# One maximum instruction over two PSUM banks of score products, and the fourth product moved beside the third

**Profile.** One profiled execution on the slowest core, in us unless ns is written; L12 is line 12 of the kernel. 1 busy time (PEld: TensorE's weight loads), 2 busy tenths in 40 slices (PEclk: granted clock), 3 DMA queues, 4 the chain that ended last, 5 costly groups with the idle time before them and its releaser, 6 DMA issues.

```text
span 556.4 us, 10988 instructions
## 1 busy us (share of the span) xinstructions
PE 529.7 (95%) x2761; PEld 438.3 (79%) x2761; DVE 473.7 (85%) x830; ACT 411.3 (74%) x746; POOL 95.2 (17%) x114
## 2 busy tenths in 40 slices
PE   3389999999999999999999999999999999999996
PEld 3277888878988888888888888888888888888884
DVE  6677999996647999999999999999999999999983
ACT  2556888882216888888888888888888888888885
POOL 6243873002214833000000020000000110000000
PEclk9688999999999999999999999999999999999999
DMA  9967865564554665555555565555555655555600
GB/s 247 202 172 193 201 167 142 127 146 109 150 151 120 170 176 123 132 132 132 132 120 122 121 158 120 122 132 132 132 129 120 163 122 123 121 122 132 155 17 19
DMA packets 63861, 76.59 MB, mean 138 GB/s; under 512 B 8896, under 2 KB 36576, under 8 KB 63840
## 3 DMA queue, kind: packets, MB, share of 16 engines
q1 hardware_dynamic: 59584, 70.05, 53.4%
q0 software_dynamic: 1664, 4.20, 2.4%
q10 hardware_dynamic: 2592, 2.10, 1.5%
HBM read 11.29 MB, written 4.72 MB: 29 GB/s over the span
## 4 chain that ended last, share of the span: by engine, by line
PE 92%; DVE 3%; DMA 2%; ACTq 1%; issue 1%; ACT 1%; SPq 0%
PE M L1012 11%; PE SC L1025 11%; PE OUT L1040 11%; PE OUT L1039 11%; PE SC L1026 10%; PE OUT L1041 10%; PE OUT L1069 10%; PE OUT L1100 3%; PE OUT L1101 3%; PE OUT L1102 3%; PE OUT L1166 2%; PE M L1166 2%; PE M L1085 1%; DMA k_hl<-lo_made 1%; PE SC L1155 1%; PE SC L1157 1%
## 5 line engine op out<-in xcount | busy, mean ns | idle before, releaser
L821 DVE TENSOR_REDUCE negmax<-M 128x1 fp32r<-128x512 f32 x256 | 170.2, 685 | 37.4 <-PE M L1012 33.8
L666 ACT ACTIVATE probs<-SC 128x1024 f32<-128x1024 f32 x128 | 133.5, 1043 | 69.8 <-PE SC L1026 69.8
L830 DVE TENSOR_TENSOR p_lo<-probs,p_hi 128x1024 fp32r<-128x1024 f32 x128 | 155.2, 1213 | 2.0 <-ACT p_hi L675 1.9
L675 ACT ACTIVATE p_hi<-SC 128x1024 fp32r<-128x1024 f32 x128 | 134.1, 1048 | 0.0
L1012 PE MATMUL M<-k_hl,q_hh 128*128 128x512 f32 x256 | 98.3, 426 | 9.4 <-DMA k_hl<-lo_made 7.6
L1025 PE MATMUL SC<-q_hh,k_hl 128*128 128x512 f32 x256 | 101.6, 397 | 0.0
L1026 PE MATMUL SC<-q_ml,k_1h 128*128 128x512 f32 x256 | 101.3, 396 | 0.0
L1040 PE MATMUL OUT<-p_hi,xa_cur 128*128 128x512 f32 x252 | 100.1, 397 | 0.0
L1039 PE MATMUL OUT<-p_hi,xa_cur 128*128 128x512 f32 x252 | 99.7, 396 | 0.0
L1041 PE MATMUL OUT<-p_lo,xa_cur 128*128 128x512 f32 x252 | 99.4, 394 | 0.0
L659 ACT ACTIVATE y_sb<-OUT,rden 128x128 f32<-128x128 f32 x256 | 80.5, 375 | 2.7 <-DVE rden L837 2.5
(11 more groups left out here) (169 smaller groups left out, 590.0 us busy)
## 6 DMA issues: line engine op xcount, KB each, us to landing
q_hh<-hi_made SPq DMA_DIRECT2D x124, 128.0 KB, 2.3
k_hl<-hi_made SPq DMA_DIRECT2D x62, 128.0 KB, 2.2
k_hl<-lo_made SPq DMA_DIRECT2D x62, 128.0 KB, 2.4
q_ml<-lo_made SPq DMA_DIRECT2D x62, 128.0 KB, 2.4
k_1h<-hi_made SPq DMA_DIRECT2D x62, 128.0 KB, 2.4
w_cur<-W SPq DMA_DIRECT2D x60, 128.0 KB, 2.0
w_cur<-in_L_ffn_w SPq DMA_DIRECT2D x16, 256.0 KB, 3.0
xa_cur<-xa POOLq DMA_DIRECT2D x8, 256.0 KB, 2.6
```

Of the source, the lines that this page charges most:

```text
L666: act.activation(probs[half][:, :], SC[half][:, :], ACT.Exp, scale=SCALE)
L675: act.activation(p_hi[s.par][:, half * 2:half * 2 + 2, :].rearrange("p n t -> p (n t)"), SC[half][:, :], ACT.Exp, scale=SCALE).then_inc(p_ ...
L821: dve.tensor_reduce(negmax[s1.par][:, j % 2, j // 2 * 32:j // 2 * 32 + 1], M[j % 2][:, :], AX.X, ALU.max, negate=True).then_inc(max_ok, 1)
L830: dve.tensor_tensor(lo, probs[half][:, :], hi.bitcast(fp32), ALU.subtract).then_inc(p_lo_ok, 1)
```

**Old kernel.**

| | before |
|---|---|
| time, median of 3 runs | 559.77 us (558.15 to 559.81) |
| time of the profiled execution | 558.25 us |
| its span | 556.4 us |
| TensorE (PE) matmuls busy | 529.7 us, 95% of the span |
| weight loads (PEld) | 438.3 us, 79% |
| VectorE (DVE) | 473.7 us, 85% |
| ScalarE (ACT) | 411.3 us, 74% |
| GpSimd (POOL) | 95.2 us, 17% |
| mean granted TensorE clock | 0.984 of full speed |

**Reference program.**

```python
def _L0_attn_ref(x, Q, K, VO):            # x 4x512x128, Q and K 16x64x128, VO 16x128x128
    xq = jnp.einsum('btd,hrd->bthr', x, Q)
    xk = jnp.einsum('bud,hrd->buhr', x, K)
    scores = jnp.einsum('bthr,buhr->bthu', xq, xk) / sqrt(dim)
    attn = jax.nn.softmax(scores, axis=3)
    return jnp.einsum('bthu,bud,hde->bte', attn, x, VO)

def _L0_ffn_ref(x, wg, w1, b1, w2, b2):   # 8 experts, hidden size 512
    combine, dispatch = _top1_gate(tokens, wg, capacity)
    dispatched = jnp.einsum('sec,sm->ecm', dispatch, tokens)
    h = jax.nn.relu(jnp.einsum('ecm,emf->ecf', dispatched, w1) + b1[:, None, :])
    expert_out = jnp.einsum('ecf,efm->ecm', h, w2) + b2[:, None, :]
    return jnp.einsum('sec,ecm->sm', combine, expert_out).reshape(x.shape)

xn = _layernorm(x, axis=-1)
x = x + _L0_attn_ref(xn, Q, K, VO) + _L0_ffn_ref(xn, wg, w1, b1, w2, b2)
```

**Change tried.** The two banks become one tensor `Mboth` of two banks. VectorE reads both with one `tensor_reduce` of 128 x 2 x 512 and writes two maxima, so `max_ok` rises twice a step and not four times. TensorE makes the maxima products in pairs: the fourth stands right behind the third, ahead of the second half of the scores, and `m_made` rises once a pair. The first product of a step now waits for the shift copies out of `M[1]` that only the second waited for, and the third waits for the maximum of both banks, where it waited for that of the first.

```diff
--- before.py
+++ after.py
@@ -141,7 +141,8 @@
 
 
         SC = [bank("SC0", 2), bank("SC1", 2)]
-        M = [bank("M0"), bank("M1")]
+        Mboth = bank("M", 2)
+        M = [Mboth[:, 0:512], Mboth[:, 512:1024]]
         OUT = [bank("OUT0"), bank("OUT1")]
         SCbank = [SC[n // 2][:, (n % 2) * 512:(n % 2) * 512 + 512] for n in range(4)]
         WT = [OUT[1], OUT[0], M[0], M[1]]
@@ -811,15 +812,14 @@
                 s = Step(quad, k)
                 s2, s1, a4 = Step(quad, k - 2), Step(quad, k + 1), Step(quad, k + 4)
 
-                def maxima(tiles):
-                    for j in tiles:
-                        dve.wait_ge(m_made, s1.n * NT + j + 1)
-                        if j == 0 and not s1.at_least(2):
-                            dve.wait_ge(pad_ok, 10)
-                        elif j == 0:
-                            dve.wait_ge(shift_made, s1.n - 1)
-                        dve.tensor_reduce(negmax[s1.par][:, j % 2, j // 2 * 32:j // 2 * 32 + 1], M[j % 2][:, :], AX.X, ALU.max,
-                                          negate=True).then_inc(max_ok, 1)
+                def maxima(half):
+                    dve.wait_ge(m_made, s1.n * 2 + half + 1)
+                    if half == 0 and not s1.at_least(2):
+                        dve.wait_ge(pad_ok, 10)
+                    elif half == 0:
+                        dve.wait_ge(shift_made, s1.n - 1)
+                    dve.tensor_reduce(negmax[s1.par][:, :, half * 32:half * 32 + 1].rearrange("p i o -> p (i o)"),
+                                      Mboth[:, :].rearrange("p (j t) -> p j t", j=2), AX.X, ALU.max, negate=True).then_inc(max_ok, 1)
 
                 def low_part(half):
                     dve.wait_ge(p_hi_ok, s.n * 2 + half + 1)
@@ -838,12 +838,12 @@
                                    OUT[j][:, 0:2 * (D + 1)].rearrange("p (n e) -> p n e", n=2)[:, :, D:D + 1]).then_inc(rden_ok, 1)
 
                 if s1.real():
-                    maxima(range(0, 2))
+                    maxima(0)
                 if s2.real():
                     reciprocals(0)
                     reciprocals(1)
                 if s1.real():
-                    maxima(range(2, NT))
+                    maxima(1)
                 if s.real():
                     low_part(0)
                 if s1.real():
@@ -993,24 +993,22 @@
                 s2, before, s1 = Step(quad, k - 2), Step(quad, k - 1), Step(quad, k + 1)
                 a3, a4 = Step(quad, k + 3), Step(quad, k + 4)
 
-                def maxima(tiles):
-
-                    for j in tiles:
-                        if j == 0:
-                            pe.wait_ge(q_hh_in[s1.slot], (s1.quad + 1) * 32)
-                            pe.wait_ge(k_hl_in[s1.slot], (s1.quad + 1) * 32)
-                            if s.real():
-                                pe.wait_ge(max_ok, s.n * NT + NT - 1)
-                            else:
-                                pe.wait_ge(w_ok, 4)
-                        elif j == 1:
-                            if s1.at_least(1):
-                                pe.wait_ge(shift_ok, s1.n)
-                                pe.wait_ge(shift_rest_ok, s1.n)
-                        else:
-                            pe.wait_ge(max_ok, s1.n * NT + j - 1)
-                        pe.matmul(M[j % 2][:, :], q_hh[s1.slot][:, j * P:(j + 1) * P], k_hl[s1.slot][:, :],
-                                  start=True, stop=True).then_inc(m_made, 1)
+                def maxima(half):
+
+                    if half == 0:
+                        pe.wait_ge(q_hh_in[s1.slot], (s1.quad + 1) * 32)
+                        pe.wait_ge(k_hl_in[s1.slot], (s1.quad + 1) * 32)
+                        if not s.real():
+                            pe.wait_ge(w_ok, 4)
+                        if s1.at_least(1):
+                            pe.wait_ge(shift_ok, s1.n)
+                            pe.wait_ge(shift_rest_ok, s1.n)
+                    else:
+                        pe.wait_ge(max_ok, s1.n * 2 + 1)
+
+                    for j in range(half * 2, half * 2 + 2):
+                        last = pe.matmul(M[j % 2], q_hh[s1.slot][:, j * P:(j + 1) * P], k_hl[s1.slot][:, :], start=True, stop=True)
+                    last.then_inc(m_made, 1)
 
                 def scores(half):
 
@@ -1071,16 +1069,14 @@
                         if n % 2 == 1:
                             last.then_inc(y_made, 1)
                 if s1.real():
-                    maxima(range(2, 3))
+                    maxima(1)
                 if s.real():
                     scores(1)
-                if s1.real():
-                    maxima(range(3, NT))
                 if before.real() and s.real():
                     values(0)
                 if s1.real():
 
-                    pe.wait_ge(max_ok, s1.n * NT + NT)
+                    pe.wait_ge(max_ok, s1.n * 2 + 2)
                     for i in range(2):
                         last = pe.matmul(M[1][0:33, i * P:(i + 1) * P], negmax[s1.par][:, i, :], ident_r[:, :], start=True, stop=True)
                     last.then_inc(shift_made, 1)
@@ -1135,7 +1131,7 @@
                     last.then_inc(place_made, 1)
                 elif part == "experts":
                     before_experts = 4 * EXPERTS_AT
-                    pe.wait_ge(max_ok, NT * (before_experts + 1))
+                    pe.wait_ge(max_ok, 2 * (before_experts + 1))
 
                     def transpose_rows(e, q):
                         if not (isinstance(e, int) and e < 2):
```

**Outcome.** New time over old: 1.014, so slower.

| | before | after |
|---|---|---|
| time, median | 559.23 us (4 runs, 558.15 to 559.81) | 566.95 us (4 runs, 565.82 to 568.02) |
| ratio | 1 | 1.014, 95% interval 1.0107 to 1.0173 |
| time of the profiled execution | 558.25 us | 565.92 us |
| its span | 556.4 us | 564.1 us |

A forecast was written before the change was run, and what follows sets the result against it. TensorE was taken as full in the attention steps (7.33 us each); about 0.07 us more per step, 4.2 us over 60 steps, less some tenths possible at start and end, gave 563.5 us, range 558 to 571, slower at 0.62.

The forecast's parts named there:

- TensorE is full, so less VectorE work gives nothing: Attention steps: TensorE busy all 100 us from 300 to 400 us, VectorE idle 8%, so steady 7.33 us steps can't shrink.
- The double maximum takes 1.22 us: VectorE, each pair: one maximum over both banks estimated at 1.22 us, where two back-to-back maxima take 1.28 us.
- The third product's weight load is 0.14 us late: TensorE, steady step: double maximum ends at 310.28, so the load starts at 310.33 instead of 310.19 us.
- The delay closes a loop over two steps through ScalarE, and a step grows by about 0.07 us: Steady steps: first scores, ScalarE, VectorE, third product, next scores; 0.07 us a step, 4.2 us in 60 steps.
- The fourth product and the later scores have slack: Attention steps: the fourth product and the later scores have slack on both other engines; no time added for them.
- Start and end may gain some tenths: Start and end of the kernel, where TensorE isn't full: a possible gain of some tenths of a us.
- The contrary case: Double maximum ends before the weight load is due, starting and ending steps close up: 557.5 us; faster by over 0.3%, 0.12.

**Why the forecast of the steady steps was right, and that of the rest was not.**

The change replaced two maximum instructions of 128x512 by one over both banks, and put the fourth maxima product beside the third. It was forecast at 563.5 us, 558 to 571, and took 566.95 us, where the kernel before took 559.23 us (ratio 1.014, interval 1.0107 to 1.0173). The direction was right; the size, 3.7 us forecast beside the 559.77 us then known, was half of the 7.7 us measured.

**Main cause of the measured outcome.** In the steady steps the third maxima product waits for one long maximum over both banks, where it waited for the first of two short ones. With single maxima put back for the first pair alone, and the rest of the change kept, the kernel took 561.85 us and a steady step 7.325 us, beside 7.400 with the change and 7.320 before it. That kernel keeps the fourth product in its new place and the first product's wait for the shift copies, so neither costs the steady steps their time. By the medians the joint release accounts for 5.1 of the 7.7 us; by the profiled executions, both at a mean granted clock of 0.982, for 4.2 us (564.1 against 559.9), 3.1 of them in 42 steady steps and 0.7 before the 4th shift copy. From before the change to after it, the 54 steady steps in which no GpSimd instruction held VectorE up became 4.3 us longer in all, 0.080 us each.

**"TensorE is full, so less VectorE work gives nothing": right in the steady steps.** TensorE was busy from 300 to 400 us without a gap, at steps of 7.320 us. VectorE lost 13.8 us of maxima work, and no steady step became shorter by it.

**"The double maximum takes 1.22 us": right,** 1222 ns in the mean. A single one takes 0.685 us, so two in a row take 1.28 us and one double 1.22: the merge saves 0.06 us, while the first result comes 0.54 us later (1.222 instead of 0.685 us after the start). The Trainium skill, page "VectorE: DVE Perf Modes", section "The perf-mode tier table (the rule you actually need)", lists `tensor_reduce` at 1x only, whatever the operands. The traces fit that: 512 more elements cost 1222 - 685 = 537 ns, 1.05 ns each, so the longer instruction gains no higher rate and the saving is one start alone.

**"The third product's weight load is 0.14 us late": right, in every other step.** In the two steps read, it started 0.15 us late at 307.96 us, 0.05 us after the double maximum ended, and on time at 315.28 us; steps of about 7.45 and 7.35 us take turns through the steady part.

**"The delay closes a loop over two steps through ScalarE, and a step grows by about 0.07 us": right,** with 0.080 us. The loop by its rows: from ScalarE's first exponentials at 299.99 to VectorE's second low part at 304.82, 4.83 us of unbroken ScalarE work; 1.26 us to the projections' low part; 0.61 us to the double maximum; 1.27 us to the third product's load at 307.96; and 6.82 us of TensorE's work to the next exponentials but one, at 314.78. The sum is 14.79 us, against 14.64 us for two steps of the kernel before: 0.15 us in two steps. It must come to the length of two steps, as it runs from one mark to the same mark two steps on; that the way leads through ScalarE is shown by two runs. Three quarters of VectorE's addition of output rows left out made VectorE wait 0.42 us for ScalarE, and steps stayed at 7.401 us (the kernel took 571.13 us, as GpSimd held VectorE up in three other steps and the first four steps took longer). Narrower scaled copies, which took 0.33 us from ScalarE's row between the starts of the first exponentials and of the second high part, brought them back to 7.320 us and the kernel to 561.2 us. So the loop goes through ScalarE and not through VectorE's own list.

**"The fourth product and the later scores have slack": right,** by the 7.325 us of steps with the fourth product moved and the first pair single. More than that, the move is needed: with the first pair double, the fourth product behind the scores and the second pair's maxima single, as before the change, steps took 7.612 us and the kernel 578.5 us. VectorE then waits for the fourth product after having been late already.

**"Start and end may gain some tenths": this step failed.** They lost 2.0 us: by VectorE's shift copy, of which each step has one, 1.49 us before the 4th and 0.55 us behind the 62nd. The forecast read only one steady step, and took less VectorE work for a gain where TensorE isn't full. It also had no term for GpSimd, beside which three steps in the middle lost another 1.5 us, some 0.2 us of it the 0.08 us of every step. Measured, by place:

- 1.5 us before the 4th shift copy. There nothing else covers the wait between products and maxima. Two products, two maxima, two products, two maxima overlapped before; after, each pair waits for the whole other pair. First before, then after:

```profile
23.75 1.29 DVE L821 TENSOR_REDUCE negmax<-M 128x1 fp32r<-128x512 f32 x2 [3.19 <-PE M L1012]
...
24.49 1.39 PE L1012 MATMUL M<-k_hl,q_hh 128*128 128x512 f32 x2 [0.36 <-DVE negmax L821]
...
26.67 0.42 PE L1085 MATMUL M<-ident_r,negmax 128*33 128x128 f32 x2 [0.79 <-DVE negmax L821]
```
```profile
23.35 1.23 DVE L821 TENSOR_REDUCE negmax<-M 128x2 fp32r<-128x1024 f32 x1 [2.84 <-PE M L1010]
...
24.63 1.22 PE L1010 MATMUL M<-k_hl,q_hh 128*128 128x512 f32 x2 [1.32 <-DVE negmax L821]
...
27.18 0.42 PE L1081 MATMUL M<-ident_r,negmax 128*33 128x128 f32 x2 [1.32 <-DVE negmax L821]
```

  From the first maximum to the product that transposes the maxima it takes 27.18 - 23.35 = 3.83 us instead of 26.67 - 23.75 = 2.92. With single maxima in the first pair alone it takes 3.46 us, and 0.8 us of the 1.5 were left. The 0.9 us here are firm: with GpSimd's first subtraction later, the same stretch again took 3.82 us. The 1.5 us aren't: that kernel has the same instructions up to the 4th shift copy and reached it at 59.31 instead of 57.89 us. How much of the 1.5 us is the granted clock (0.62 after and 0.68 before, from 20 to 35 us) isn't separated.

- 1.1 us in one step (8.38 instead of 7.31 us). A GpSimd subtraction started at 88.29 us, and VectorE's low part beside it, from 88.54, took 2.17 us instead of 1.23; the step lasted 8.38 us. Before the change the two stood nearly as close, at 86.53 and 86.64 us, but there it was GpSimd that was held up (2.48 us instead of 1.3), and nothing waited for it. With GpSimd's subtraction made to start after the low part, the low part took 1.23 us and the step 7.43 us. Which of the two pays is not set by the change alone: with narrower scaled copies GpSimd paid (2.52 us), with single maxima in the first pair VectorE did (2.25 us). The Trainium skill, page "SBUF — State Buffer", section "Who interferes with whom", says that a VectorE instruction with two SBUF inputs contends with a GpSimd instruction that reads SBUF, and that "Issue order, not op shape, decides who blocks." The trace agrees on the first. On the second the change's trace agrees, as GpSimd started first and VectorE was held; in the trace before, GpSimd is shown to start first by 0.11 us and yet was the one held. Either the rule or GpSimd's shown start, which is rough, is off there, and the runs don't say which.

- 0.45 us in the two steps after 207 us, where GpSimd scales the experts' rows for 3.63 us. VectorE's low part started before that was done, 3.24 us behind its start before the change and 2.97 us after it, and was held longer (first before, then after):

```profile
210.00 1.48 DVE L830 TENSOR_TENSOR p_lo<-probs,p_hi 128x1024 fp32r<-128x1024 f32 x1
```
```profile
213.33 1.75 DVE L830 TENSOR_TENSOR p_lo<-probs,p_hi 128x1024 fp32r<-128x1024 f32 x1
```

  That is 0.27 us, and the 0.08 us of each step make 0.16.

- 0.55 us behind the 62nd shift copy, 0.23 of it in the last two steps. No run took this apart. The experts' step won 0.16 us.

The contrary case, that the double maximum would end before the load is due, came true in every other step, but the loop over two steps made up for it.

**What to carry to other kernels.**

Merging two instructions saves one start-up but postpones the first result. Before merging, find who waits for that first result and whether its slack is larger than the delay; here 0.06 us were saved, the release came 0.54 us later, and 0.15 us of it stuck out. Follow a small lateness through every engine to where it comes back: if the way is two steps long, half of it is paid in each step. Read the filling of a pipeline, and the places where a second engine runs beside VectorE, as stretches of their own.

**What the runs showed of the hardware that was not expected.**

- A two-operand instruction of VectorE and one of GpSimd, all operands in SBUF, didn't run together: the one that was held ended 1.1 to 1.2 us after the other, whatever the other's length. With VectorE held it took 2.17 instead of 1.23 us, and 4.45 us beside a GpSimd instruction of 3.49 us; with GpSimd held it took 2.48 instead of 1.3 us. Less than 0.2 us decides which of them pays. GpSimd was held where the profile shows it to start first by 0.11, 0.12 and 0.15 us; VectorE was held at 0.12, 0.16 and 0.25 us and above, so by the shown starts the border isn't sharp. A kernel with less VectorE work ran 571.13 us where the one with more ran 566.95; in the traces this accounts for 3.8 of the 5.7 us between them.
- A busy share of 100% doesn't mean the same rate of work: TensorE showed 100 of 100 us with steps of 7.320 us and with steps of 7.400 us, at a granted clock of 1.00 in both. The count of product records is rough (507 and 503, but 505 with narrower scaled copies, at steps of 7.320 us).
- Executions of the same kernel differ by 2 us, in part with the granted clock. The changed kernel took 565.8 and 565.9 us where its mean granted clock was 0.981 and 0.982, and 568.0 us in both executions where it was 0.977 and 0.973. The mean doesn't tell all: the kernel before took 558.25 and 560.42 us, both at 0.979. Where a trace has a lower clock, it lies in the first 50 us: with GpSimd's subtraction later it was 0.66 from 35 to 50 us, with the change alone 0.77.
